# Decoder layer on 8 cores: feed-forward chunks 4 to 7 computed for both batch rows at once with the weights stationary

## The edit

For chunks 4 to 7 the weights become the stationary operand, in tiles of 128 hidden columns, and the 224 tokens of both batch rows move; gate and linear part of a tile land in the two halves of a bank (24 matmuls for a piece of 128 hidden columns of both rows). The product then already stands with hidden columns on the partitions, and goes to the Hadamard matmul without a transposition. Chunks 0 to 3 stay as they were, for row 0 ahead of these pieces and for row 1 behind them; `WORK` has the 16 pieces and `DONE` the 12 groups of butterflies. For chunks 4 to 7 these handle both rows in one instruction. The down weights `g0` to `g3` go to the slots of `f4` to `f7` in place of those of `f0` to `f3`, and the places of the late loads and splits move accordingly. The layer norm's transposition for row 1 stands inside piece 3, earlier than before.

```diff
@@ -37,31 +37,33 @@
 PIECES = FT // W2T
 UNITS = NB * HQ
 TILES = NB * KT
-TS = 5
-
-
-ITEMS = [(j, c) for j, chunks in ((0, range(TS)), (1, range(TS - 1)), (0, range(TS, CHUNKS)), (1, range(TS - 1, CHUNKS))) for c in chunks]
-LEVELS = [(width, j, n) for block in range(2) for j in range(NB)
-          for width, n in ((2, 2 * block), (2, 2 * block + 1), (4, block)) + ((8, 0),) * block]
+
+
+
+HALF = CHUNKS // 2
+WORK = [(0, c, None) for c in range(HALF)] + [(None, c, t) for c in range(HALF, CHUNKS) for t in range(2)] + [(1, c, None) for c in range(HALF)]
+DONE = [(0, c) for c in range(HALF)] + [(None, c) for c in range(HALF, CHUNKS)] + [(1, c) for c in range(HALF)]
+TURNS = [p for p, piece in enumerate(WORK) if piece[2] is None]
+LEVELS = [(2, 0, 0), (2, 0, 1), (4, 0, 0), (2, None, 2), (2, None, 3), (4, None, 1), (8, 0, 0), (2, 1, 0), (2, 1, 1), (4, 1, 0), (8, 1, 0)]
 QUADS = (0, 2, 1, 3)
 
 
 SLOT = {"wk": 7, "wv": 1, "ctx0": 2, "xk": 3, "ctx1": 4, "wo": 6, "xv": 5, "xo": 0, "f0": 1, "f1": 3, "f2": 6, "f3": 2, "f4": 7, "f5": 4,
-        "f6": 5, "f7": 0, "g0": 1, "g1": 3, "g2": 6, "g3": 2}
+        "f6": 5, "f7": 0, "g0": 7, "g1": 4, "g2": 5, "g3": 0}
 SPLITS = list(SLOT)
 SLOTS = 8
 
 
 FREE = {"xq": (("k_ready", 2),), "xo": (("q_ready", 2),), "f0": (("v_ready", 2),), "f1": (("ck_ready", 8),), "f2": (("y1_ready", 2),),
         "f3": (("cv_ready", 3),), "f4": (("cq_ready", 2),), "f5": (("cv_ready", 6),), "f6": (("cv_ready", 6),),
-        "f7": (("y2_ready", 2),), "g0": (("rows_ready", TS + 1),), "g1": (("rows_ready", TS + 2),),
-        "g2": (("rows_ready", TS + 3),), "g3": (("rows_ready", TS + 4),)}
+        "f7": (("y2_ready", 2),), "g0": (("rows_ready", HALF + 2),), "g1": (("rows_ready", HALF + 4),),
+        "g2": (("rows_ready", HALF + 6),), "g3": (("rows_ready", HALF + 8),)}
 
 
 LATE_HI = {2: (("f5", 0),), 3: (("f5", 1),), 4: (("f6", 0),), 5: (("f6", 1),), 6: (("f7", 0), ("f7", 1)), 7: (("g0", 0),), 8: (("g0", 1),),
-           9: (("g1", 0), ("g1", 1)), 10: (("g2", 0),), 11: (("g2", 1),), 12: (("g3", 0),), 13: (("g3", 1),)}
-LATE_LO = {2: (("f5", 0),), 3: (("f5", 1),), 4: (("f6", 0),), 5: (("f6", 1),), 6: (("f7", 0), ("f7", 1)), 7: (("g0", 0),), 8: (("g0", 1),),
-           9: (("g1", 0),), 11: (("g1", 1), ("g2", 0)), 12: (("g2", 1),)}
+           9: (("g1", 0),), 10: (("g1", 1),), 11: (("g2", 0),), 12: (("g2", 1),), 13: (("g3", 0),), 14: (("g3", 1),)}
+LATE_LO = {3: (("f5", 0), ("f5", 1)), 4: (("f6", 0),), 5: (("f6", 1),), 6: (("f7", 0), ("f7", 1)), 7: (("g0", 0),), 8: (("g0", 1),),
+           9: (("g1", 0),), 10: (("g1", 1),), 11: (("g2", 0),), 12: (("g2", 1),)}
 
 ROW_PARTS = ("wo",)
...
+def tokens(j):
+    return slice(0, PT) if j is None else slice(j * T, (j + 1) * T)
 
...
         hid = [over("hid_hi", "stage", 2 * FT * PT, [P, FT, PT], F32R), over("hid_lo", "stage", FT * PT, [P, FT, PT], F32R)]
         rows_h = stage[0:T, 10752:10752 + 2 * HC].rearrange("t (i n) -> t i n", n=HC)
         gs = stage[0:T, 11264:11264 + 2 * HC].rearrange("t (b n) -> t b n", b=2)
+        gc = stage[:, 11264:11264 + 2 * HC].rearrange("p (b n) -> p b n", b=2)[:, :, 0:PT]
         ht = stage[:, 11776:11776 + 2 * PT].rearrange("p (b n) -> p b n", b=2)
 
         bank = [scope.enter_context(nc.psum_tensor(f"bank{n}", [P, 512], F32)) for n in range(8)]
@@ -462,31 +469,51 @@
                                       False, c == KC - 1, skip_group_check=True)
                 last.then_inc(s["y2_ready"], 1)
 
-            def up_rows(p, kcs):
-
-                j, c = ITEMS[p]
+            def up(p, kcs):
+
+                j, c, tile = WORK[p]
+                w = chunk(c)
                 if p >= 4:
                     pe.wait_ge(s["rhf_done"], p - 3)
                 split_ready(f"f{c}")
                 for kc in kcs:
-                    last = three_pass(pe, bank[p % 4][0:T, :].rearrange("t (two d) -> t two d", two=2),
-                                      both(xt, slice(None), kc, slice(j * T, (j + 1) * T)), both(chunk(c), slice(None), kc), kc == 0, kc == KC - 1)
+                    if tile is None:
+                        last = three_pass(pe, bank[p % 4][0:T, :].rearrange("t (two d) -> t two d", two=2),
+                                          both(xt, slice(None), kc, tokens(j)), both(w, slice(None), kc), kc == 0, kc == KC - 1)
+                    else:
+                        for two in range(2):
+                            last = three_pass(pe, bank[p % 4][:, two * PT:(two + 1) * PT],
+                                              both(w, slice(None), kc, two, slice(tile * P, (tile + 1) * P)), both(xt, slice(None), kc),
+                                              kc == 0 and two == 0, kc == KC - 1, skip_group_check=True)
                 if kcs[-1] == KC - 1:
                     last.then_inc(s["rows_ready"], 1)
 
+            def near_read(q):
+
+
+                if q >= 2:
+                    pe.wait_ge(s["near_step"], 2 * (q - 1))
+
             def turn(p):
 
+                q = DONE.index(WORK[p][0:2])
                 pe.wait_ge(s["rhf_done"], p + 1)
-                if p >= 2:
-                    pe.wait_ge(s["near_step"], 2 * (p - 1))
+                near_read(q)
                 for t in range(2):
-                    last = pe.transpose(bank[4 + p % 2][:, t * T:(t + 1) * T], rows_h[:, p % 2, t * P:(t + 1) * P], ident[0:T, 0:T])
+                    last = pe.transpose(bank[4 + q % 2][:, t * T:(t + 1) * T], rows_h[:, p % 2, t * P:(t + 1) * P], ident[0:T, 0:T])
                 last.then_inc(s["turned"], 1)
 
             def hadamard(p):
 
-                pe.wait_ge(s["ht_done"], p + 1)
-                pe.matmul(bank[4 + p % 2][:, PT:2 * PT], had[:], ht[:, p % 2], start=True, stop=True).then_inc(s["hd_ready"], 1)
+                j, c, tile = WORK[p]
+                q = DONE.index((j, c))
+                if tile is None:
+                    pe.wait_ge(s["ht_done"], TURNS.index(p) + 1)
+                else:
+                    pe.wait_ge(s["rhf_done"], p + 1)
+                    near_read(q)
+                half = 1 if tile is None else tile
+                pe.matmul(bank[4 + q % 2][:, half * PT:(half + 1) * PT], had[:], ht[:, p % 2], start=True, stop=True).then_inc(s["hd_ready"], 1)
 
...
@@ -598,23 +625,26 @@
             pe.wait_ge(s["cexp_done"], HQ * TILES)
             pe.wait_ge(s["xt_lo_done"], 3)
             pe.wait_ge(s["had_in"], 16)
-            for p in range(len(ITEMS)):
-                if p == TS - 1:
+            for p in range(len(WORK)):
+                if p == HALF:
+                    pe.wait_ge(s["xt_lo_done"], 4)
+                up(p, range(2))
+                if p == 2:
+                    turn(1)
+                    hadamard(0)
+                elif p >= 2 and p - 1 in TURNS:
+                    turn(p - 1)
+                elif p >= 2:
+                    hadamard(p - 1)
+                if p == HALF - 1:
                     transpose_x(2, 1, out_bank(1, 1))
-                if p == TS:
-                    pe.wait_ge(s["xt_lo_done"], 4)
-                up_rows(p, range(2))
-                if p >= 2:
-                    turn(p - 1)
-                if p == 2:
-                    hadamard(0)
-                up_rows(p, range(2, KC))
+                up(p, range(2, KC))
                 if p == 1:
                     cross_output(1)
                     turn(0)
-                if p >= 2:
+                if p >= 2 and p - 1 in TURNS:
                     hadamard(p - 1)
-            last = len(ITEMS) - 1
+            last = len(WORK) - 1
             down(0, QUADS[0], bank[6], (0, 1))
             turn(last)
...
@@ -721,23 +751,30 @@
                 act.activation(xt[0][:, :, j * T:(j + 1) * T], out_bank(j, 1)[:, 0:QT].rearrange("p (c t) -> p c t", c=KC),
                                ACT.Copy).then_inc(s["xt_hi_done"], 1)
 
-            def rows_gate(p):
+            def gate(p):
+
+                tile = WORK[p][2]
                 act.wait_ge(s["rows_ready"], p + 1)
                 if p >= 2:
                     act.wait_ge(s["rhf_done"], p - 1)
-                act.activation(gs[:, p % 2], bank[p % 4][0:T, 0:HC], ACT.Silu).then_inc(s["rsilu_done"], 1)
+                out, src = (gs[:, p % 2], bank[p % 4][0:T, 0:HC]) if tile is None else (gc[:, p % 2], bank[p % 4][:, 0:PT])
+                act.activation(out, src, ACT.Silu).then_inc(s["rsilu_done"], 1)
 
             def turned(p):
-                act.wait_ge(s["turned"], p + 1)
+
+                q = DONE.index(WORK[p][0:2])
+                act.wait_ge(s["turned"], TURNS.index(p) + 1)
                 if p >= 2:
                     act.wait_ge(s["hd_ready"], p - 1)
-                act.activation(ht[:, p % 2], bank[4 + p % 2][:, 0:PT], ACT.Copy).then_inc(s["ht_done"], 1)
+                act.activation(ht[:, p % 2], bank[4 + q % 2][:, 0:PT], ACT.Copy).then_inc(s["ht_done"], 1)
 
             def odd(p):
 
-                j, c = ITEMS[p]
+                j, c, tile = WORK[p]
```

(88 more changed lines are left out.)

## The computation

```python
x = x + attn(_layernorm(x))            # 16 heads of 32, fixed 32x32 factors Wdown, Wup
x = x + xattn(_layernorm(x), ctx)      # 375 context tokens, mask, delta with its own layer norm
x = x + _L0_ffn_ref(_layernorm(x), W1, W2, W3)

def fwht(x):                           # Walsh-Hadamard transform along the last axis, n = 2048
    n = x.shape[-1]
    h = 1
    while h < n:
        xb = x.reshape(-1, n // (2 * h), 2, h)
        a = xb[:, :, 0, :]
        b = xb[:, :, 1, :]
        x = jnp.stack([a + b, a - b], axis=2).reshape(-1, n)
        h *= 2
    return x / sqrt(n)

def _L0_ffn_ref(x, W1, W2, W3):        # x [16, 112, 512]; W1, W3 [2048, 512]; W2 [512, 2048]
    up_gate = jnp.einsum('bsd,hd->bsh', x, W1)
    up_lin = jnp.einsum('bsd,hd->bsh', x, W3)
    hidden = jax.nn.silu(up_gate) * up_lin
    hidden = fwht(hidden)
    return jnp.einsum('bsh,dh->bsd', hidden, W2)
```

## Baseline

| what | value |
|---|---|
| time, median of 3 runs | 197.93 us (196.16 to 198.52) |
| the profiled execution: time, span | 196.87 us, 194.7 us |
| spans of the 8 cores | 192.6 to 194.7 us, granted clock 1.00 on each |
| TensorE busy from 140 to 150 us | 10.00 of 10.00 us |
| VectorE busy in the same stretch | 7.85 us |
| VectorE, low part of half a weight (L867, 128x1024) | 1.23 us each |
| ScalarE, high part of half a weight (L635, 128x1024) | 1.05 us each |
| chain of waits from 140 us on | matmul lines L86, L87, L88 84%, L489 7%, L483 3.5% |

### Profiler output for the unedited kernel

How to read it: one execution, slowest core, us unless ns; L and a number is a source line. 1 busy time by engine, 2 the same in 40 slices (tenths; PEclk the granted TensorE clock), 3 DMA queues, 4 the chain that set the end, 5 groups by cost and what they waited for, 6 DMA issues and landing times.

```text
span 194.6 us, 3603 instructions; the slowest of 8 cores (192.6 to 194.7 us)
## 1 busy us (share of the span) xinstructions
PE 187.9 (97%) x1434; PEld 149.8 (77%) x1434; DVE 139.5 (72%) x258; ACT 99.5 (51%) x184; POOL 26.1 (13%) x48
## 2 busy tenths in 40 slices
PE   8896999999999999999999999999999999999994
PEld 8796877988877788778777677777777777777773
DVE  0754549998974854979497797898787699898202
ACT  3336675887673742385463654456757564714000
POOL 1620000562153200610002100300000000000000
PEclk9999999999999999999999999999999999999999
DMA  5898969999845000850169100600689100000101
GB/s 126 182 235 202 283 167 256 269 267 231 227 145 202 15 0 0 209 226 3 46 226 322 60 0 3 216 2 0 216 291 314 45 0 0 0 3 0 47 0 47
DMA packets 9603, 24.73 MB, mean 127 GB/s; under 512 B 1655, under 2 KB 3159, under 8 KB 9588
## 3 DMA queue, kind: packets, MB, share of 16 engines
q1 hardware_dynamic: 9348, 24.45, 43.9%
q10 hardware_dynamic: 240, 0.07, 0.2%
HBM read 24.06 MB, written 0.46 MB: 126 GB/s over the span
## 4 chain that ended last, share of the span: by engine, by line
PE 86%; DMA 7%; DVE 3%; ACT 2%; SPq 1%; issue 0%; DVEq 0%; ACTq 0%
PE bank L86 20%; PE bank L88 20%; PE bank L87 19%; DMA raw<-in_wk 5%; PE bank L362 4%; PE bank L489 3%; PE bank L445 3%; PE bank L433 3%; PE bank L449 3%; DMA x<-in_x 2%; PE bank L404 2%; PE bank L483 2%; DVE stage L939 2%; PE bank L397 2%; PE bank L412 1%; DVE slot_lo L867 1%
## 5 line engine op out<-in xcount | busy, mean ns | idle before, releaser
L867 DVE TENSOR_TENSOR slot_lo<-raw,slot_hi 128x1024 fp32r<-128x1024 f32 (+1 forms) x40 | 48.9, 1235 | 11.2 <-ACT slot_hi L635 11.1
L635 ACT ACTIVATE slot_hi<-raw 128x1024 fp32r<-128x1024 f32 (+1 forms) x40 | 40.7, 1032 | 8.1 <-DMA raw<-in_wk 4.1
L86 PE MATMUL bank<-slot_hi,xt_hi 128*112 128x512 f32 x88 | 38.4, 437 | 0.2 <-DVE slot_lo L867 0.2
L88 PE MATMUL bank<-slot_hi,xt_lo 128*112 128x512 f32 x88 | 34.7, 394 | 0.0
L87 PE MATMUL bank<-slot_lo,xt_hi 128*112 128x512 f32 x88 | 34.6, 393 | 0.0
L86 PE MATMUL bank<-slot_hi 128*128 128x376 f32 (+1 forms) x56 | 21.3, 380 | 0.1
L87 PE MATMUL bank<-slot_lo,slot_hi 128*128 128x376 f32 (+1 forms) x56 | 20.2, 361 | 0.0
L88 PE MATMUL bank<-slot_hi,slot_lo 128*128 128x376 f32 (+1 forms) x56 | 20.1, 360 | 0.0
L88 PEld LDWEIGHTS bank<-slot_hi,xt_lo 128*112 128x112 f32 x88 | 15.3, 174 | 5.0
L86 PEld LDWEIGHTS bank<-slot_hi,xt_hi 128*112 128x112 f32 x88 | 15.4, 175 | 4.0 <-DVE slot_lo L867 0.4
L87 PEld LDWEIGHTS bank<-slot_lo,xt_hi 128*112 128x112 f32 x88 | 15.5, 176 | 3.2
(11 more groups left out here) (119 smaller groups left out, 321.8 us busy)
## 6 DMA issues: line engine op xcount, KB each, us to landing
raw<-in_f SPq DMA_DIRECT2D x16, 512.0 KB, 7.2
raw<-in_g SPq DMA_DIRECT2D x8, 512.0 KB, 6.1
raw<-in_ctx SPq DMA_DIRECT2D x4, 375.0 KB, 8.3
raw<-in_wq SPq DMA_DIRECT2D x4, 256.0 KB, 5.9
raw<-in_wk SPq DMA_DIRECT2D x2, 512.0 KB, 9.3
raw<-in_wv SPq DMA_DIRECT2D x2, 512.0 KB, 10.7
raw<-in_xk SPq DMA_DIRECT2D x2, 512.0 KB, 6.0
raw<-in_wo SPq DMA_DIRECT2D x8, 128.0 KB, 7.2
```

Of the source, the lines that this page charges most:

```text
L86: pe.matmul(out, w[0], m[0], start=start, stop=False, **kind)
L88: return pe.matmul(out, w[1], m[0], start=False, stop=stop, **kind)
L635: act.activation(hi, src, ACT.Copy).then_inc(s["split_hi"], 1)
L867: dve.tensor_tensor(lo, src, f32(hi), ALU.subtract).then_inc(s["split_lo"], 1)
```

## On the chip

New time over old: 0.9925, so faster.

| | before | after |
|---|---|---|
| median time | 197.66 us (12 runs) | 195.61 us (12 runs) |
| ratio, 95% interval | | 0.9925 [0.9896, 0.9953] |
| span of the profiled execution | 194.7 us | 193.5 us |
| spans of the 8 cores | 192.6 to 194.7 us | 190.7 to 193.5 us |

The change makes the kernel about 0.75% faster, 1.5 us by the ratio.

What follows compares the result with a forecast made beforehand. TensorE was taken to bound the kernel: eight pieces save 2.0 us, 0.7 us returns as stalls behind VectorE, so 1.3 us less of 197.9 us gives 196.6 us, range 194.8 to 198.8.

Steps and rivals of the forecast that it cites:

- What bounds the stage: Whole kernel: TensorE bounds it, busy 97% of the span against 72% for VectorE.
- The saving of a piece: Each of the eight changed pieces: 0.25 us less TensorE time, 2.0 us in all.
- The pair of transpositions: TensorE, dropped from each changed piece: 0.65 us with the pair against 0.46 us without, so 0.19 us.
- the new form: Matmuls of a changed piece: twenty-four at 0.1125 us, 2.70 us, against twelve old ones, 2.76 us; 0.06 us saved.
- The waits: TensorE stalls because VectorE's butterflies for both rows come ahead of the next hidden product: 0.7 us given back.
- piece 12: Around it a width-4 level, 2 x 1.1 us, and a split of 1.22 us: more than a 3.2 us piece holds.
- Row 1's normalised input: Layer norm output for row 1: wanted one chunk earlier, ready just in time.
- the down weights: Late loads: they arrive later, but several pieces ahead of use.
- the end behind the last Hadamard matmul: End of the kernel, four and four down products: unchanged.
- The strongest way to a slower kernel: VectorE delays eight hidden products by 0.5 us, row 1's input 1 us late: about 200.9 us; no chance of its own.

## Looking back

### Why the prediction was right, and which terms were off

The forecast was 196.6 us, 1.3 us under the 197.9 us of before, from 2.0 us saved less 0.7 us of waits. The time was 195.61 us in the first comparison and 196.42 in a second one, where the same changed kernel ran again; by the ratios that is 0.75% and 0.38% under the kernel before in the same comparison.

**The main cause.** TensorE bounds the feed-forward stage, and each of the eight pieces of chunks 4 to 7 now takes it 3.06 us where it took 3.33 to 3.37. Between the first and the last Hadamard matmul the stage fell from 49.1 to 48.0 us on every core, while the 22.8 us behind it stayed. With nearly all of VectorE's width-2 and width-4 work for both rows left out the stage was 46.8 us, 2.3 us under the kernel before, so these levels cost 1.24 us in waits. One wait of 0.08 us was left even there; TensorE's own work allows 2.4 us, and 1.3 of it are lost to waits for VectorE.

**What bounds the stage: right.** With one pair of transpositions of unused data put back behind each of the eight pieces the distance of two pieces rose from 3.06 to 3.26 us and the stage by 0.95 us. TensorE has no slack except where it waits for VectorE.

**The saving of a piece, forecast 0.25 us: mechanism right, size somewhat low, 0.30 measured.** The pair of transpositions was put at 0.19 us and costs 0.20. The other 0.1 us is the new form: 24 matmuls of 224 columns at 0.111 us are 2.67 us, 12 of 512 columns at 0.230 (ten plain distances of the kernel before take 2.30 us) are 2.76 (0.09 us less; 0.06 was forecast, because one new matmul was put at 0.1125 us). The two distances say the same: 3.36 us with the old form and 3.26 with the new one and the pair put back. Eight pieces give 2.4 and not 2.0 us.

The Trainium skill, page "TensorE: Matmul & The Clock Gate", section "What happens when you issue a matmul", says that the next weights load while the current matmul runs. The trace agrees: a load of 128 columns is listed with 0.19 us, and the matmuls that need one each follow 0.111 us apart without a gap, at a granted clock of 1.00, which is the upper level of 2.4 GHz.

**The waits, forecast 0.7 us: mis-sized, 1.3 measured, half of them where the forecast priced none.** The mechanism was named in general: VectorE goes through its program in order, and the butterflies of both rows stand ahead of the next hidden product. The forecast sized it at one place only, piece 12, because a width-4 level and a low part (VectorE's share in splitting a weight) come on top there. The waits at this place were 0.6 us, near the forecast, but these two instructions made only 0.1 us of them, ahead of piece 13's transpositions; 0.5 us came ahead of piece 12's transpositions, behind the near steps and the width-2 level. The forecast gave no working for its 0.7 us, so that this place came near it is in part luck. Another 0.6 us came at the Hadamard matmul of piece 8, which the forecast did not price (0.51 us in the distance 7 to 8 and 0.10 in 8 to 9). There, in the changed kernel's trace, silu was done at 144.72 us and the product started only at 145.58 us, behind two near steps and two level instructions of 0.62 us. With the product ahead of the butterflies in pieces 6, 8 and 10 that wait was gone, nothing came in its place, and the stage fell by 0.61 us. The last 0.08 us is at the Hadamard matmul of piece 5, whose product started at 135.79 us behind a low part of 1.22 us, with silu done at 135.47. So the two errors, 0.4 us too little saved and 0.6 us too little given back, nearly cancelled, and that is luck: 1.3 us forecast, 1.1 us in the stage.

**What was forecast to stay: right.** Row 1's normalised input was ready 0.2 us ahead of the matmul that reads it. No wait of TensorE for the down weights appeared, and the end behind the last Hadamard matmul takes 22.8 us before and after. The strongest way to a slower kernel, half a microsecond in each of the eight pieces, happened at one of these pieces in full (7 to 8: 3.57 against 3.06 us), not at eight: VectorE has butterflies of both rows ahead of a product only in pieces 6, 8, 10 and 12, and the width-2 level among them only in 8 and 12; with the near steps alone, in 6 and 10, no wait appeared. The input of row 1 was not late at all.

**What stays open.** By the ratios the gain was 1.5 us in one comparison and 0.75 us in the other (by the medians 2.05 and 0.64); the stage's 1.1 us lies within both intervals. In the second comparison the mean span of the eight cores, over the runs that the ratio counts, was 193.47 us before and 192.45 after, 1.0 us less, which fits the stage. Of the 2.2 us by which the kernel with the small levels was faster than the changed one by the medians, the stage shows 1.24. The order was changed in pieces 6, 8 and 10 only: that the product of piece 12 would gain by it too is likely from the same pattern, but no run shows it. How much the weights' low parts add, which stand ahead of the near steps in pieces 8 and 12, was not tried either; with them in place and the levels small the waits at both pieces were gone.

### What to carry to other kernels

When the work of two batches is merged into one instruction, each burst on the helping engine gets longer (a width-2 level instruction took 0.39 us for one row and 0.62 for both): place what the bounding engine waits for ahead of the bursts in the program of the helping engine. Here that order alone was worth 0.6 us, more than half of the net gain of the whole change (1.1 us in the stage). And size such waits at every place where the pattern stands, not only at the most crowded one: take the moment when the input is ready, add what stands ahead in program order, and compare with the slot of the consumer.

### What the runs showed of the hardware

- A pair of 112x112 transpositions between two matmul streams cost TensorE 0.20 us, although the pair is listed with 0.36 us. Durations of overlapped matmuls overstate their price; distances of starts give it.
- Twice as many weight loads did not make a piece longer: matmuls of 224 moving columns with a new 128-column weight each ran at 0.111 us, 0.50 ns a column, against 0.230 us or 0.45 ns a column with 512. The extra per column, whose cause no run here shows, was outweighed by 12.5% fewer columns (24 x 224 against 12 x 512).
- The stage's length repeated within 0.06 us over the 8 cores and two profiles, while the time ahead of it, the same code in each kernel, spread over 2 to 3 us (119.9 to 122.7 us in the first of these profiles). An effect of 1 us was far sharper in the stage than in the medians.
